# Packing two samples into each Gram product of a recommendation tower (Trainium2, one core)

## The chip, the cores and the metric

The kernel runs on one core of one Trainium2 chip. The metric is the device time of that core in microseconds; smaller is better. Engines are named as in the profile: PE (TensorE), PEld (its weight loads), DVE (VectorE), ACT (ScalarE), POOL (GpSimd), SP (SyncE).

## What is computed

```python
e = jnp.stack([tbl_0[ids[:, 0]], ..., tbl_25[ids[:, 25]]], axis=1)   # 2048 samples, 26 tables, 128 wide
all_emb = jnp.concatenate([r_bottom_output[:, None, :], e], axis=1)  # 27 vectors for each sample
gram = jnp.einsum('bfd,bgd->bfg', all_emb, all_emb)
z = gram[:, _TRIU_I, _TRIU_J]                                        # 351 pairs for each sample
h = jnp.concatenate([z, r_bottom_output], axis=1)
h = jnp.maximum(h @ W_top1 + b_top1, 0.0)                            # 479 -> 512
h = jnp.maximum(h @ W_top2 + b_top2, 0.0)                            # 512 -> 256
y = h @ W_top3                                                       # 256 -> 1
```

Everything is float32. For each of the 2048 samples a 27 by 27 Gram matrix is formed, and its upper triangle goes through three dense layers.

## The kernel before

The batch is cut into 16 tiles of 128 samples, and each tile into 4 blocks of 32 samples, so 64 blocks, numbered b. Every engine runs an order written out by hand, `step(b)` for b from 0 to 63, with semaphores between the engines.

**Embeddings come in two ways.** The rows of the 16 largest tables, and in some tiles of 4 more, are gathered by POOL with indirect DMAs (`pool.indirect_dma_start`, L274): 280 of them, four to a unit, 70 units in all. A unit goes to one of `RING` buffers of `X`, and POOL may start unit n when PE has transposed unit n - `RING`. PE transposes the unit into `xt_ps` (`transposes`, L285), and ACT (even units) or DVE (odd units) copies it into `XT`, which holds for each sample 27 columns of 128 values (`move_xt`, L426 and L430). The small "hot" tables are held on the chip, each split into three bf16 parts. DVE builds a one-hot matrix from the ids (`one_hot`, L450), PE multiplies (`lookups`, L320; 24 or 30 products for each table and pair of tiles, two buffers `hot_ps`), and ACT places the result in `XT` (`place_hot`, L577). Product group i+2 waits until `place_hot(i)` and `one_hot(i+2)` are done. Lookups of the next pair of tiles are spread over the blocks of this pair, 33 or 34 products in each of blocks 0 to 55, none in the last eight.

**Gram.** `gram(b)` (L302) makes one product for each sample: stationary 128 by 27, moving 128 by 26, float32, into one of four 32-column groups of the array, with the result at one of four 32-partition quarters of `gram_ps`. The trace has two records for each such product, so 64 for a block. After four blocks DVE turns the whole of `gram_ps` in 32 by 32 pieces into `Z` (`z_transpose`, L458), folds the triangle (`fold`, L466 and L471), and PE transposes it (`z_transposes`, L342) for the dense layers (`layer1` L359 and L362, `relu` L595, `layer2` L375, `layer3` L489 and L491), which trail by one to three tiles. PE's order in a step is: `transposes` of the next block, `lookup_slice`, `gram`, `mlp`.

**The start.** SP loads the hot tables in 20 pieces through four `stage` buffers. ACT and DVE split each in three (`split_first` L603, `split_rest` L500, `split_second` L610, `split_last` L507). Splits of the last four tables stand in steps 0 to 3. SP's later loads of ids (`load_high_ids`, L220) stand in its queue behind the pieces.

Of the kernel before, what the change touches and what calls it, by code (L numbers as in the profile page):

```python
# [5 lines left out]
P = 128  # L6
BATCH = 2048
TILES = BATCH // P
D = 128
TABLES = 26  # L10
SLOTS = TABLES + 1
PAD = 32
# [16 lines left out]
RING = 7  # L29
# [3 lines left out]
PIECES = 1  # L33
GROUPS_PER_BANK = 16
# [51 lines left out]
def build(nc, table, rows_in, hot_ids, hot_tables, bottom_t, w1, b1, w2, row_vecs, out):  # L86
# [9 lines left out]
    SLICES = PIECES * BLOCKS * 2  # L96

    with ExitStack() as ctx:
        def sb(name, shape, dt=fp32):
            return ctx.enter_context(nc.sbuf_tensor(name, shape, dt))  # L100
# [4 lines left out]
        def sem(name):  # L105
            return ctx.enter_context(nc.semaphore(name))
# [5 lines left out]
        XT = sb("XT", [P, XTILES, P, SLOTS])  # L112
# [3 lines left out]
        stage = [sb(f"stage{s}", [ROWS, PIECE_MAX * D]) for s in range(STAGES)]  # L116
        tab = [sb(f"tab{u}", [ROWS, PARTS, HC[u] * D], bf16) for u in range(HOT)]
        onehot = [sb(f"onehot{s}", [ROWS, HC_MAX, WIDE], bf16) for s in range(2)]
        bottomT = sb("bottomT", [P, TILES, P])
        Z = sb("Z", [P, NG, PAD])  # L120
        folded = sb("folded", [P, HALF + 1, NG])
        fill_mask = sb("fill_mask", [P, HALF - 1, HALF - 1])
        ZT = [sb(f"ZT{s}", [P, len(CHUNKS), 2, P]) for s in range(2)]
# [4 lines left out]
        h1T = sb("h1T", [P, C1, 2 * P])  # L128
# [37 lines left out]
        gram_full = sem("gram_full")  # L166
        z_ready = sem("z_ready")
# [27 lines left out]
        def ended(b):  # L195


            n = b // (2 * BLOCKS) + 1
            if n == GROUPS:
                return []  # L200
            per_block = PIECES * (b % (2 * BLOCKS))
            low = PRODUCTS[n][-1] * per_block // SLICES
            high = PRODUCTS[n][-1] * (per_block + PIECES) // SLICES
            return [FIRST[n] + u for u in range(HOTS[n]) if low < PRODUCTS[n][u + 1] <= high]
# [74 lines left out]
        def _(pe):  # L279
# [8 lines left out]
            def gram(b, piece):  # L288

                t, j = b // BLOCKS, b % BLOCKS  # L290
                if piece == 0:
                    for n in UNITS_OF[b]:
                        pe.wait_ge(xt_moved[n % 2], n // 2 + 1)
                    if j == 0:
                        pe.wait_ge(hot_placed, FIRST[t // 2 + 1])
                        pe.wait_ge(bottom_placed, t + 1)
                        wait(pe, z_ready, t)
                count = PAD // PIECES
                for pos in range(PAD * j + count * piece, PAD * j + count * (piece + 1)):
                    group, q = pos // 4, pos % 4  # L300
                    at = NG * (group % GROUPS_PER_BANK)
                    mm = pe.matmul(gram_ps[PAD * q:PAD * q + SLOTS, group // GROUPS_PER_BANK, at:at + NG],  # L302
                                   XT[:, t % XTILES, pos, :], XT[:, t % XTILES, pos, 1:SLOTS], start=True, stop=True)
                if piece == PIECES - 1:
                    mm.then_inc(gram_full, 1)
# [19 lines left out]
            def lookup_slice(b, s):  # L325

                n = b // (2 * BLOCKS) + 1
                if n < GROUPS:
                    k = PIECES * (b % (2 * BLOCKS)) + s
                    lookups(n, PRODUCTS[n][-1] * k // SLICES, PRODUCTS[n][-1] * (k + 1) // SLICES)  # L330

# [63 lines left out]
            def step(b):  # L395
                for n in UNITS_OF.get(b + 1, []):
                    transposes(n)
                for s in range(PIECES):
                    lookup_slice(b, s)
                    gram(b, s)  # L400
                mlp(b // BLOCKS, b % BLOCKS)
# [30 lines left out]

        @block.vector
        def _(dve):
# [19 lines left out]
            def z_transpose(t):  # L454

                dve.wait_ge(gram_full, BLOCKS * (t + 1))
                wait(dve, folded_all, t)
                dve.transpose(Z[:].rearrange("p g (b m) -> p g b m", b=2),  # L458
                              gram_ps[:, :, 0:NG * GROUPS_PER_BANK].rearrange("p b (m g) -> p g b m", g=NG)
                              ).then_inc(z_ready, 1)  # L460
# [76 lines left out]
            dve.memset(gram_ps[:], 0.0).then_inc(pads_zero, 1)  # L537
# [17 lines left out]
            for b in range(TILES * BLOCKS):  # L555
                step(b)
            z_transpose(TILES - 1)
# [7 lines left out]
        def _(act):  # L565
# [22 lines left out]
            def relu(g, c):  # L588

                tiles = JOBS[g]  # L590
                act.wait_ge(h1_full, C1 * g + (c + 1 if g == len(JOBS) - 1 else c - c % 2 + 2))
                if c == 0:
                    wait(act, h2_full, tiles[0] if len(tiles) == 2 else tiles[0] - 1)
                at = P * (tiles[0] % 2)
                act.activation(h1T[:, c, at:at + P * len(tiles)], h1_bank(g, c), ACT.Relu,  # L595
                               bias=b1_sb[:, c:c + 1]).then_inc(h1_moved, 1)
# [25 lines left out]
            def step(b):  # L622
# [89 lines left out]
```

## Time and profile before

| | |
|---|---|
| median of 3 runs (lowest, highest) | 417.62 us (416.07, 418.09) |
| the profiled execution | 417.1 us |
| its span | 415.3 us |
| granted clock of PE over the span | 0.996 |
| busy: PE, PEld | 382.2 us (92%), 328.0 us (79%) |
| busy: POOL, DVE, ACT | 305.8 us (74%), 193.2 us (47%), 109.2 us (26%) |

The span runs from the first to the last instruction, and 1.8 us lie around it. POOL's busy time leaves out what it spends between gathers. The ends of PE's records are modelled: a product's record lasts longer than the time until the next may start, so the pace is read from starts.

### The profile page before, as it was taken

The numbers are of one execution on the slowest core, as the hardware profiler recorded it, in microseconds if no ns is written. First come the engines' busy times: TensorE is split into PE (matmuls) and PEld (weight loads), VectorE is DVE, ScalarE is ACT, GpSimd is POOL, SyncE is SP. The second block draws the span as 40 slices with busy tenths as digits, with TensorE's granted clock in tenths as the row PEclk, the third lists the DMA queues.
The fourth block names the chain that finished last, engine by engine and source line by source line (L and its number), as shares of the span: only waits on it lengthen the run. The fifth ranks groups of instructions, "written<-read, shape, count | busy, mean of one in ns | idle before, by whom it ended". The sixth has DMA issues, their size and how long they took to land.

```text
span 415.3 us, 14512 instructions
## 1 busy us (share of the span) xinstructions
PE 382.2 (92%) x6640; PEld 328.0 (79%) x6640; DVE 193.2 (47%) x259; ACT 109.2 (26%) x196; POOL 305.8 (74%) x289
## 2 busy tenths in 40 slices
PE   0888969999999999998999999999999999998797
PEld 0677857888887888787887888878887888886586
DVE  6896767444443533353543535335434444413232
ACT  4564733212121222121121122211221131211211
POOL 6777778777777777777777777777777777777600
PEclk9999989999999999999999999999999999999999
DMA  5585681212112122112112121122231111112200
GB/s 174 164 260 187 173 293 41 74 51 77 54 46 57 51 83 84 47 52 81 51 52 79 54 78 53 47 58 54 77 85 46 54 52 47 46 52 54 60 2 1
DMA packets 15211, 32.70 MB, mean 79 GB/s; under 512 B 5424, under 2 KB 5936, under 8 KB 14896
## 3 DMA queue, kind: packets, MB, share of 16 engines
q0 software_dynamic: 8960, 18.37, 16.3%
q1 hardware_dynamic: 6192, 13.43, 9.8%
q8 instruction: 52, 0.85, 0.8%
q14 instruction: 7, 0.06, 0.0%
HBM read 31.76 MB, written 0.01 MB: 77 GB/s over the span
## 4 chain that ended last, share of the span: by engine, by line
POOL 39%; PE 34%; issue 12%; DVE 8%; DMA 4%; ACT 2%; POOLq 0%; SPq 0%; ACTq 0%; DVEq 0%
POOL X L274 39%; PE hot_ps L320 19%; PE zh_ps L375 4%; PE gram_ps L302 3%; PE h_ps L362 3%; PE xt_ps L285 3%; DVE onehot L450 2%; DVE tab L507 2%; DMA ids_wide<-in_hot_ids_dram 2%; DVE stage L500 2%; PE h_ps L359 1%; DMA X<-in_table_dram,rows_sb 1%; ACT tab L610 1%; DMA stage<-in_hot_dram 1%; DMA rows_sb<-in_rows_dram 1%
## 5 line engine op out<-in xcount | busy, mean ns | idle before, releaser
L274 POOL DMA_INDIRECT X<-in_table_dram,rows_sb x280 | 304.5, 1087 | 86.8 <-issue 82.9
L320 PE MATMUL hot_ps<-onehot,tab 128*128 128x256 bf16 x1800 | 210.6, 275 | 18.5 <-ACT tab L610 11.3
L320 PEld LDWEIGHTS hot_ps<-onehot,tab 128*128 128x128 bf16 x1800 | 177.3, 99 | 41.5 <-issue 20.0
L450 DVE TENSOR_TENSOR onehot<-ids_wide,row_wide 128x2048 bf16<-128x2048 int16 (+1 forms) x68 | 90.8, 1336 | 118.5 <-PE hot_ps L320 110.7
L577 ACT COPY XT<-hot_ps 128x256 f32<-128x256 f32 x68 | 45.8, 673 | 94.0 <-PE hot_ps L320 93.9
L302 PEld LDWEIGHTS gram_ps<-XT 128*27 128x27 f32 x4096 | 44.4, 105 | 16.6 <-issue 14.5
L302 PE MATMUL gram_ps<-XT 128*27 128x26 f32 x4096 | 52.8, 192 | 1.6 <-DVE Z L458 0.9
L430 ACT COPY XT<-xt_ps 128x512 f32<-128x512 f32 x32 | 19.4, 605 | 116.8 <-PE xt_ps L285 116.8
L285 PE MATMUL xt_ps<-ident,X 128*128 128x128 f32 x280 | 42.5, 277 | 6.1 <-DMA X<-in_table_dram,rows_sb 6.1
L362 PE MATMUL h_ps<-ZT,w_sb 128*128 128x256 f32 (+3 forms) x198 | 45.1, 363 | 0.0
L285 PEld LDWEIGHTS xt_ps<-ident,X 128*128 128x128 f32 x280 | 33.0, 141 | 12.1 <-DMA X<-in_table_dram,rows_sb 7.9
L362 PEld LDWEIGHTS h_ps<-ZT,w_sb 128*128 128x128 f32 (+1 forms) x198 | 35.7, 191 | 4.3
L430 DVE COPY XT<-xt_ps 128x512 f32<-128x512 f32 x32 | 22.0, 687 | 33.3 <-PE xt_ps L285 33.3
L375 PE MATMUL zh_ps<-w_sb,h1T 128*128 128x256 f32 x128 | 31.6, 390 | 3.9 <-DVE h L489 3.9
L595 ACT ACTIVATE h1T<-h_ps,b_sb 128x256 f32<-128x256 f32 (+1 forms) x33 | 13.4, 455 | 62.3 <-PE h_ps L362 56.6
L375 PEld LDWEIGHTS zh_ps<-w_sb,h1T 128*128 128x128 f32 x128 | 23.0, 189 | 7.4 <-DVE h L489 4.7
L458 DVE STREAM_TRANSPOSE Z<-gram_ps 128x832 f32<-128x832 f32 x16 | 16.7, 1046 | 13.7 <-PE gram_ps L302 13.7
L480 DVE COPY ZT<-zh_ps 128x384 f32<-128x384 f32 x15 | 8.4, 557 | 29.6 <-PE zh_ps L342 29.6
L359 PE MATMUL h_ps<-bottomT,w_sb 128*128 128x256 f32 (+1 forms) x66 | 21.0, 400 | 0.1
L610 ACT CAST tab<-stage 128x512 bf16<-128x512 f32 (+1 forms) x20 | 13.4, 671 | 10.0 <-DVE stage L500 9.8
L603 ACT CAST tab<-stage 128x512 bf16<-128x512 f32 (+1 forms) x20 | 13.3, 687 | 9.3 <-DMA stage<-in_hot_dram 9.3
L500 DVE TENSOR_TENSOR stage<-stage,tab 128x512 f32<-128x512 f32 (+1 forms) x20 | 14.8, 756 | 0.6 <-ACT tab L603 0.6
(39 smaller groups left out, 93.5 us busy)
## 6 DMA issues: line engine op xcount, KB each, us to landing
X<-in_table_dram,rows_sb POOLq DMA_INDIRECT x280
ids_wide<-in_hot_ids_dram SPq DMA_DIRECT2D x13, 320.0 KB, 3.7
stage<-in_hot_dram SPq DMA_DIRECT2D x10, 320.0 KB, 3.7
stage<-in_hot_dram SPq DMA_DIRECT2D x10, 256.0 KB, 3.1
bottomT<-in_bottom_t_dram SPq DMA_DIRECT2D x1, 1024.0 KB, 7.0
w_sb<-in_w_dram SPq DMA_DIRECT2D x1, 1024.0 KB, 9.8
w_sb<-in_w_dram SPq DMA_DIRECT2D x1, 512.0 KB, 11.4
vec_sb<-in_vecs_dram SPq DMA_DIRECT2D x1, 256.0 KB, 11.4
```

Of the source, the lines that this page charges most:

```text
L274: pool.indirect_dma_start(X[:, n % RING, k, :], None, table, bass.IndirectOffsetOnAxis(idx[:, column:column + 1], 0)).then_inc(gathered[n ...
L285: mm = pe.transpose(xt_ps[n % 2][:, P * k:P * (k + 1)], X[:, n % RING, k, :], ident[:])
L302: mm = pe.matmul(gram_ps[PAD * q:PAD * q + SLOTS, group // GROUPS_PER_BANK, at:at + NG], XT[:, t % XTILES, pos, :], XT[:, t % XTILES, pos, ...
L320: mm = pe.matmul(hot_ps[i % 2][:, 0:WIDE], tab[u][:, part, D * c:D * (c + 1)], onehot[i % 2][:, c, :], start=(c == 0 and part == 0), stop= ...
L359: pe.matmul(h1_bank(g, c), w1_sb[:, len(CHUNKS), P * c:P * (c + 1)], bottomT[:, tiles[0]:tiles[0] + count, :], start=True, stop=False)
L362: mm = pe.matmul(h1_bank(g, c), w1_sb[0:k, j, P * c:P * (c + 1)], ZT[g % 2][0:k, j, 0:count, :], start=False, stop=(j == len(CHUNKS) - 1))
L375: mm = pe.matmul(zh_ps[:, 0:N2], h1T[:, c, P * (t % 2):P * (t % 2 + 1)], w2_sb[:, c, :], start=(c == 0), stop=(c == C1 - 1))
L430: copy(XT[:, t % XTILES, PAD * j:PAD * (j + 1), 0:ALWAYS].rearrange("d s (k f) -> d s k f", f=FOUR), xt_ps[b][:].rearrange("d (k s f) -> d ...
L450: dve.tensor_tensor(onehot[i % 2][:, 0:HC[u], :], ids_wide[:, u:u + 1, :].to_broadcast([ROWS, HC[u], WIDE]), row_wide[:, 0:HC[u], :], ALU. ...
L500: dve.tensor_tensor(part, part, tab[u][:, 0, at], ALU.subtract).then_inc(rest, 1)
L577: act.copy(XT[:, at:at + 2, :, hot_slot(u)], hot_ps[i % 2][:, 0:WIDE].rearrange("d (t s) -> d t s", t=2)).then_inc(hot_placed, 1)
L610: act.copy(tab[u][:, 1, at], stage[q % STAGES][:, 0:at.stop - at.start]).then_inc(part1, 1)
```

## The change

Two samples share one Gram product. Its stationary operand is 128 by 64 (two samples of 32 columns, the last 5 of each zero), its moving operand 128 by 52, and the result lies in one of two 64-partition halves. Each half holds four 32-row blocks: the two diagonal ones are wanted, the others are products between different samples. A block has 16 products instead of 32. `XT` gets 32 columns a sample instead of 27, and its padding is set to zero at the start instead of `gram_ps`. `gram_ps` is now two buffers by block. After every block ACT copies the diagonal blocks from `gram_ps` to `gram_sb` in SBUF with four copies (`keep_gram`); for the last block ACT makes two and DVE two. `z_transpose` reads `gram_sb` instead of `gram_ps`. `RING` is 6 instead of 7, and `h1T` and `ZT` lie in the space of the `stage` buffers, with one more wait (`part2`) in the first `relu`.

```diff
-RING = 7
+RING = 6
+PAIR = 2
+HALF_ROWS = PAIR * PAD
+GROUPS_PER_BLOCK = PAD // 4
-        XT = sb("XT", [P, XTILES, P, SLOTS])
+        XT = sb("XT", [P, XTILES, P, PAD])
+        gram_sb = sb("gram_sb", [P, NG, PAD])
...
-            def gram(b, piece):
+            def gram(b):
...
-                        wait(pe, z_ready, t)
-                count = PAD // PIECES
-                for pos in range(PAD * j + count * piece, PAD * j + count * (piece + 1)):
-                    group, q = pos // 4, pos % 4
-                    at = NG * (group % GROUPS_PER_BANK)
-                    mm = pe.matmul(gram_ps[PAD * q:PAD * q + SLOTS, group // GROUPS_PER_BANK, at:at + NG],
-                                   XT[:, t % XTILES, pos, :], XT[:, t % XTILES, pos, 1:SLOTS], start=True, stop=True)
+                wait(pe, gram_kept, b - 1)
+                for k in range(PAD // PAIR):
+                    pos, rows, at = PAD * j + PAIR * k, HALF_ROWS * (k % 2), PAIR * NG * (k // 2)
+                    pair = XT[:, t % XTILES, pos:pos + PAIR, :]
+                    mm = pe.matmul(gram_ps[rows:rows + HALF_ROWS, b % 2, at:at + PAIR * NG],
+                                   pair.rearrange("d s f -> d (s f)"), pair[:, :, 1:SLOTS], start=True, stop=True)
+                mm.then_inc(gram_full, 1)
...
+        def keep_gram(eng, copy, b, quadrants):
+            t, j = b // BLOCKS, b % BLOCKS
+            eng.wait_ge(gram_full, b + 1)
+            wait(eng, z_ready, t)
+            for q in quadrants:
+                rows = slice(PAD * q, PAD * (q + 1))
+                mine = slice(NG * (q % PAIR), NG * (q % PAIR + 1))
+                kept = copy(gram_sb[rows, :, GROUPS_PER_BLOCK * j:GROUPS_PER_BLOCK * (j + 1)].rearrange("p n g -> p g n"),
+                            gram_ps[rows, b % 2, 0:GROUPS_PER_BLOCK * PAIR * NG
+                                    ].rearrange("p (g n) -> p g n", n=PAIR * NG)[:, :, mine])
+            kept.then_inc(gram_kept, 1)
...
-                dve.wait_ge(gram_full, BLOCKS * (t + 1))
+                dve.wait_ge(gram_kept, BLOCKS * (t + 1) + (1 if t == TILES - 1 else 0))
                 wait(dve, folded_all, t)
-                dve.transpose(Z[:].rearrange("p g (b m) -> p g b m", b=2),
-                              gram_ps[:, :, 0:NG * GROUPS_PER_BANK].rearrange("p b (m g) -> p g b m", g=NG)
+                dve.transpose(Z[:].rearrange("p n m -> p (n m)"), gram_sb[:].rearrange("p n g -> p (n g)")
                               ).then_inc(z_ready, 1)
...
-            dve.memset(gram_ps[:], 0.0).then_inc(pads_zero, 1)
+            dve.memset(XT[:, :, :, SLOTS:PAD], 0.0).then_inc(pads_zero, 1)
...
+            keep_gram(dve, nc.vector.tensor_copy, TILES * BLOCKS - 1, (2, 3))
             z_transpose(TILES - 1)
...
+                if g == 0 and c == 0:
+                    act.wait_ge(part2, 2 * HOT)
...
+                keep_gram(act, nc.scalar.copy, b, (0, 1) if b == TILES * BLOCKS - 1 else (0, 1, 2, 3))
```

ACT's `keep_gram(b)` stands at the end of its step b, behind the splits of steps 0 to 3. Loops that ran over `PIECES` (1 before) lose that level, which changes nothing.

## Rows read from the trace of the kernel before

**Rows 1.** Page of the profile, part 1: busy time and share of the span.

```profile
PE 382.2 (92%) x6640; PEld 328.0 (79%) x6640; DVE 193.2 (47%) x259; ACT 109.2 (26%) x196; POOL 305.8 (74%) x289
```

**Rows 2.** Waits: who waited for whom; total us, times, longest us.

```profile
PE xt_ps L285 <- DMA X<-in_table_dram,rows_sb: 6.1, 5, 1.7
...
PE zh_ps L375 <- DVE h L489: 3.9, 6, 0.8
...
POOL X L274 <- PE xt_ps L285: 2.1, 7, 0.3
```

**Rows 3.** One line's instructions, L274: duration min/median/max ns, first and last start.

```profile
L274 POOL DMA_INDIRECT X<-in_table_dram,rows_sb x280: 941/947/2252, 4.0 to 392.6; - x140
```

**Rows 4.** Timeline, the stream's end: start us, us, engine, line, operation, idle before.

```profile
392.56 0.95 POOL L274 DMA_INDIRECT X<-in_table_dram,rows_sb  x1 [0.30 <-issue]
...
395.09 0.66 PE L285 MATMUL xt_ps<-ident,X 128*128 128x128 f32 x4 [1.48 <-DMA X<-in_table_dram,rows_sb]
```

**Rows 5.** Timeline of PE around the last lookups.

```profile
366.91 3.88 PE L320 MATMUL hot_ps<-onehot,tab 128*128 128x256 bf16 x34
...
381.42 0.65 PE L285 MATMUL xt_ps<-ident,X 128*128 128x128 f32 x4 [1.29 <-DMA X<-in_table_dram,rows_sb]
```

**Rows 6.** Groups by form: busy us, mean ns of one, idle before.

```profile
L274 POOL DMA_INDIRECT X<-in_table_dram,rows_sb x280 | 304.5, 1087 | 86.8 <-issue 82.9 <-PE xt_ps L285 2.1 <-DVE rows_sb L535 1.7
...
L302 PE MATMUL gram_ps<-XT 128*27 128x26 f32 x4096 | 52.8, 192 | 1.6 <-DVE Z L458 0.9 <-issue 0.4
...
L577 ACT COPY XT<-hot_ps 128x256 f32<-128x256 f32 x68 | 45.8, 673 | 94.0 <-PE hot_ps L320 93.9
L302 PEld LDWEIGHTS gram_ps<-XT 128*27 128x27 f32 x4096 | 44.4, 105 | 16.6 <-issue 14.5 <-ACT XT L430 0.4
...
L362 PEld LDWEIGHTS h_ps<-ZT,w_sb 128*128 128x128 f32 x132 | 23.9, 190 | 2.9
...
L430 ACT COPY XT<-xt_ps 128x512 f32<-128x512 f32 x32 | 19.4, 605 | 116.8 <-PE xt_ps L285 116.8
...
L362 PE MATMUL h_ps<-ZT,w_sb 128*128 128x128 f32 x20 | 3.0, 275 | 0.0
```

**Rows 7.** Timeline of PE: a Gram block, its follower, six products.

```profile
205.26 0.74 PE L302 MATMUL gram_ps<-XT 128*27 128x26 f32 x64
...
205.92 0.70 PE L359 MATMUL h_ps<-bottomT,w_sb 128*128 128x256 f32 x2
...
407.25 0.83 PE L362 MATMUL h_ps<-ZT,w_sb 128*128 128x128 f32 x6
```

**Rows 8.** Timeline of DVE and POOL, 199 to 212 us.

```profile
199.41 1.05 DVE L458 STREAM_TRANSPOSE Z<-gram_ps 128x832 f32<-128x832 f32 x1 [0.89 <-PE gram_ps L302]
...
199.64 0.95 POOL L274 DMA_INDIRECT X<-in_table_dram,rows_sb  x1 [0.30 <-issue]
...
209.70 1.49 DVE L450 TENSOR_TENSOR onehot<-ids_wide,row_wide 128x2560 bf16<-128x2560 int16 x1 [4.01 <-PE hot_ps L320]
...
209.79 2.23 POOL L274 DMA_INDIRECT X<-in_table_dram,rows_sb  x1 [0.30 <-issue]
```

**Rows 9.** Timeline, start of the kernel and the first four blocks.

```profile
3.89 0.91 DVE L537 MEMSET gram_ps<- 128x1024 f32 x1 [0.21 <-issue]
...
48.46 0.43 SPq L220 DMA_DIRECT2D ids_wide<-in_hot_ids_dram  x1
...
57.96 1.46 ACT L610 CAST tab<-stage 128x640 bf16<-128x640 f32 x2 [6.68 <-DVE stage L500]
...
60.09 0.98 PEld L302 LDWEIGHTS gram_ps<-XT 128*27 128x27 f32 x64 [0.41 <-ACT XT L430]
```

**Rows 10.** Timeline, tail.

```profile
400.97 1.04 DVE L458 STREAM_TRANSPOSE Z<-gram_ps 128x832 f32<-128x832 f32 x1
...
402.57 0.35 DVE L471 COPY_PREDICATED folded<-fill_mask,Z 128x144 f32<-128x144 int32 x1
...
404.52 0.49 PE L342 MATMUL xt_ps<-ident,folded 128*128 128x128 f32 x3
```

More of the change, by code:

```diff
@@ L32 @@
 STAGES = 4
-PIECES = 1
-GROUPS_PER_BANK = 16
+PAIR = 2
+HALF_ROWS = PAIR * PAD
+GROUPS_PER_BLOCK = PAD // 4
 CHUNKS = [min(P, PAIRS - P * c) for c in range(-(-PAIRS // P))]
@@ L95, in build @@
     PRODUCTS = [[PARTS * sum(HC[:u]) for u in range(h + 1)] for h in HOTS]
-    SLICES = PIECES * BLOCKS * 2
+    SLICES = BLOCKS * 2
     with ExitStack() as ctx:
@@ L115, in build @@
         row_wide = sb("row_wide", [P, HC_MAX, WIDE], i16)
-        stage = [sb(f"stage{s}", [ROWS, PIECE_MAX * D]) for s in range(STAGES)]
+        stage_sb = sb("stage_sb", [ROWS, STAGES * PIECE_MAX * D])
+        stage = [stage_sb[:, PIECE_MAX * D * s:PIECE_MAX * D * (s + 1)] for s in range(STAGES)]
         tab = [sb(f"tab{u}", [ROWS, PARTS, HC[u] * D], bf16) for u in range(HOT)]
@@ L122, in build @@
         fill_mask = sb("fill_mask", [P, HALF - 1, HALF - 1])
-        ZT = [sb(f"ZT{s}", [P, len(CHUNKS), 2, P]) for s in range(2)]
         w1_sb = sb("w1_sb", [P, len(CHUNKS) + 1, N1])
@@ L127, in build @@
         vec_sb = sb("vec_sb", [P, 2, N2])
-        h1T = sb("h1T", [P, C1, 2 * P])
+        h1T = stage_sb[:, 0:C1 * 2 * P].rearrange("p (c s) -> p c s", c=C1)
+        zt_at = [C1 * 2 * P + len(CHUNKS) * 2 * P * s for s in range(3)]
+        ZT = [stage_sb[:, zt_at[s]:zt_at[s + 1]].rearrange("p (c t s) -> p c t s", t=2, s=P) for s in range(2)]
         h2 = sb("h2", [P, N2])
@@ L166, in build @@
         gram_full = sem("gram_full")
+        gram_kept = sem("gram_kept")
         z_ready = sem("z_ready")
@@ L200, in ended @@
                 return []
-            per_block = PIECES * (b % (2 * BLOCKS))
-            low = PRODUCTS[n][-1] * per_block // SLICES
-            high = PRODUCTS[n][-1] * (per_block + PIECES) // SLICES
+            low = PRODUCTS[n][-1] * (b % SLICES) // SLICES
+            high = PRODUCTS[n][-1] * (b % SLICES + 1) // SLICES
             return [FIRST[n] + u for u in range(HOTS[n]) if low < PRODUCTS[n][u + 1] <= high]
@@ L286, in transposes @@
                 mm.then_inc(xt_full, 1)
-            def gram(b, piece):
+            def gram(b):
                 t, j = b // BLOCKS, b % BLOCKS
[L291 to L296, printed above, removed]
-                        wait(pe, z_ready, t)
-                count = PAD // PIECES
-                for pos in range(PAD * j + count * piece, PAD * j + count * (piece + 1)):
-                    group, q = pos // 4, pos % 4
-                    at = NG * (group % GROUPS_PER_BANK)
-                    mm = pe.matmul(gram_ps[PAD * q:PAD * q + SLOTS, group // GROUPS_PER_BANK, at:at + NG],
-                                   XT[:, t % XTILES, pos, :], XT[:, t % XTILES, pos, 1:SLOTS], start=True, stop=True)
-                if piece == PIECES - 1:
-                    mm.then_inc(gram_full, 1)
+                for n in UNITS_OF[b]:
+                    pe.wait_ge(xt_moved[n % 2], n // 2 + 1)
+                if j == 0:
+                    pe.wait_ge(hot_placed, FIRST[t // 2 + 1])
+                    pe.wait_ge(bottom_placed, t + 1)
+                wait(pe, gram_kept, b - 1)
[5 more added lines that the diff above has]
+                mm.then_inc(gram_full, 1)
             def lookups(n, begin, end):
@@ L323, in lookups, with lookup_slice @@
                         mm.then_inc(hot_full, 1)
-            def lookup_slice(b, s):
+            def lookup_slice(b):
                 n = b // (2 * BLOCKS) + 1
                 if n < GROUPS:
-                    k = PIECES * (b % (2 * BLOCKS)) + s
+                    k = b % SLICES
                     lookups(n, PRODUCTS[n][-1] * k // SLICES, PRODUCTS[n][-1] * (k + 1) // SLICES)
@@ L397, in step @@
                     transposes(n)
-                for s in range(PIECES):
-                    lookup_slice(b, s)
-                    gram(b, s)
+                lookup_slice(b)
+                gram(b)
                 mlp(b // BLOCKS, b % BLOCKS)
```

## The prediction

> **What bounds the kernel now.** I read the page first. It shows PE busy for 92% of the span and no other engine above 74% [rows 1], which invites the reading that every nanosecond taken off PE is a nanosecond off the time. The waits and the timelines say that there are two bounds side by side.
>
> The first is POOL. Its 280 gathers start at 4.0 us and the last one at 392.6 us [rows 3], one after the other: all the idle time ahead of a gather is 86.8 us [rows 6], about 0.3 us for each, and the seven that the profile puts down to PE's transposes are no longer than 0.3 us either [rows 2]. So the ring of buffers has never held POOL back. The stream costs (392.6 - 4.0) / 279 = 1.39 us a gather whatever PE does. When the last gather has landed, PE transposes at 395.09, having waited 1.48 us for it [rows 4], and 20.2 us of Gram, dense layers and output follow until the span ends. A quicker PE cannot bring that gather forward.
>
> The second is PE. In 380 us it waits only five times for gathers, 6.1 us in total [rows 2]. One of them (1.4 us) is in the middle; the others come after the last lookups (366.91 + 3.88 = 370.8), beginning at 381.42 [rows 5]. Up to there PE is the one that is late, and after it, with no lookups left, it catches up. So a PE that loses a little before 380 us takes it from these 6.1 us; what it loses beyond them is added to the time. The change is judged by this asymmetry: a gain on PE is worth almost nothing, a loss of more than 6 us is paid.
>
> **The change, part by part.**
>
> *Gram products.* A block now is 64 records. Their starts are (0.74 - 0.187) / 63 = 8.8 ns apart with a record of 187 ns, and the next work on PE starts at 205.92, 0.66 us after the block began at 205.26 [rows 7]. Four column groups take turns, so one group gets a new record every 35 ns. The mean block is dearer than this one: 52.8 / 64 = 0.825 us busy [rows 6], less the 0.08 us by which a modelled end overlaps the next start, is 0.745 us.
>
> What does a record of the new form need? Six float32 products of 128 moving columns take (0.83 - 0.275) / 5 = 111 ns each [rows 6, 7], so 0.87 ns a column at most; I take 0.83. A record of 52 columns streams for 43 ns, against 22 ns for 26. The weight load's record grows from 105 ns at 27 columns to 190 ns at 128 [rows 6], 0.84 ns a column, so 64 columns need 54 ns. Only two groups take turns now, so a block is 16 rounds with two records in each. If the load hides under the other record's stream, as in the run of six just named where a load of 108 ns and a stream of 107 ns share 111 ns, a round lies between 43 ns (stream) and 54 ns (load). With the 0.12 us that the block of before spends beyond its paced starts (0.66 - 0.55, rounded up for the longer last record), the block costs 0.81 us by the one and 0.98 us by the other. I take the middle, 0.90, as nothing says which of the two ends a round. That is 0.155 us more than 0.745. The halved count of instructions brings nothing here if a round is bound by columns, since the columns streamed by one half (16 x 2 x 26) are twice those streamed by one quarter before. Over the 62 blocks ahead of the last gather this is +9.6 us, with +4.3 and +14.6 as ends. The six waits of layer 2 for DVE (3.9 us, [rows 2]) start later by as much as the Gram block is longer, and give 0.9 back.
>
> The Trainium skill (TensorE: Matmul & The Clock Gate, Part 3, "The mechanism") holds that a weight load overlaps products in flight only where the row groups differ; all loads here use all rows. By that rule load and stream would add up, 97 ns a round. The trace disagrees: 111 ns for load and stream of the full array, and 35 ns a round before where the sum would be 44. That by which it would come out is a rival below.
>
> *ACT's copies.* Four more copies a block, each from PSUM with 26 x 8 = 208 elements, every element written to a place of its own, 128 bytes from the last. The nearest row is `place_hot`, 256 elements with such writes, 673 ns; a copy with runs of four, 512 elements, takes 605 ns [rows 6]. At 0.83 ns an element the latter has 0.18 us fixed, so a scattered element costs (0.673 - 0.18) / 256 = 1.93 ns. A new copy is 0.18 + 208 x 1.93 = 0.58 us by the scattered price, 0.35 by the dense one. I take 0.58: 2.3 us a block (1.4 as the low end), 148 us in all. ACT then has 257 us, 62% of the span, so it isn't the bound by its total. In the steady part `place_hot` stands behind the copies. It is needed two lookups later, that is at least 24 products of 0.11 us after the lookup that it empties. After a Gram block followed by dense work (1.9 us on PE) the copies are covered. In the 14 steps of blocks 0 and 1 of even tiles there is nearly none: copies 2.3, a move 0.6 and a placement 0.67 end 3.6 us after the block, and the buffer can be wanted at 0.5 + 2.7 = 3.2 us. That is a stall of up to 0.4 us where a lookup ends right at the start of the slice, 0.1 on average: +1.5 us (0 to 7).
>
> *The start.* ACT's copies are now between the splits. `keep_gram(0)` stands ahead of step 1's splits and delays them by what isn't idle, about 1.1 us; SP's load of the ids at 48.46 stands behind those pieces and moves by the same [rows 9]. `keep_gram(2)` follows the split that ends at 59.4, ahead of the move for which the Gram block at 60.09 already waits 0.41 us [rows 9]: +2.2 us. The memset writes 4 x 128 x 5 = 2560 elements instead of 1024, at 0.89 ns (912 / 1024, [rows 9]) 2.3 instead of 0.9 us, on DVE, ahead of the first split: +1.4. Together +4.7 us on PE (+1.5 if the copies have the low price and the memset is hidden behind the loading). POOL has no part in it.
>
> *The rest.* The wait of `gram` for `gram_kept` is for the block before the last, over 5 us back: 0, covered by a whole step of lookups; without that cover it would be the 2.3 us of copies. `z_transpose` starts later by the copies, 2.3 us, and DVE's next move and one-hot queue behind it; the dense work that follows on PE at tile boundaries hides it, else up to 0.5 us for each of 15, in the 0 to 7 above. Reading SBUF, it keeps its 1.05 us. A ring of 6: POOL was never held with 7, and holding it only matters once PE is the late one: 0. The aliasing's wait on `part2` is for the splits, done before tile 3: 0.
>
> One thing could slow POOL. A gather that starts inside a one-hot lasts until it ends: 2.23 us instead of 0.95, where the one-hot has two operands in SBUF; the gather inside `z_transpose`, read from PSUM, took 0.95 [rows 8]. Of the stream's 304.5 us busy, 304.5 - 280 x 0.944 = 40 us are such holding [rows 3, 6]. Were `z_transpose` from SBUF to hold gathers too, 16 of them at 0.6 us would add 10 us to POOL (0 if not). I take 0, as it has one input like the PSUM form. The Trainium skill (SBUF — State Buffer, "Who interferes with whom") says that a DVE instruction with at most one SBUF input outside the two-port modes doesn't contend with GpSimd; no row here shows that for a transpose from SBUF.
>
> *The tail.* Two Gram blocks lie behind the last gather, +0.3. The last `z_transpose` began at 400.97 and the fold ended at 402.92, while PE came to it at 404.52 [rows 10]. Two copies on ACT and two on DVE (1.2 us with the wait) use most of these 1.6 us: +0.2.
>
> **The sum.** Start 4.7 + Gram 9.6 - 0.9 + stalls 1.5 = 14.9 us on PE ahead of the last gather, less the 6.1 us of gather waits = 8.8, + tail 0.5 = +9.3 us. On the profiled 417.1 us that is 426.4; the median of runs is 0.5 higher, so 427. This case's own range is 418.5 (stream price, cheap copies) to 434.
>
> **Rivals.**
> 1. *The gain that goes nowhere* (no change). If a new record costs no more to issue than an old one, 8.8 ns, a block takes 32 x 8.8 + 0.12 = 0.40 us and PE wins 0.345 x 62 = 21 us. For it: records issued at 8.8 ns look like an issue limit. Against: 52 columns cannot stream in two times 8.8 ns by any row. POOL's stream holds the end: about 418. It also holds for any block under about 0.8 us with cheap copies.
> 2. *The round doubles* with the columns, 70 ns, as if load and stream partly added in one group: block 16 x 0.070 + 0.12 = 1.24 us, +0.5 x 62 = 31, of which 10 are counted already, so +21 more: 448. Full addition, 97 ns by the skill's rule, gives 1.67 us a block, about 470.
> 3. *ACT decides.* If writes 128 bytes apart cost twice those of `place_hot` (108 apart), a copy takes 1.0 us, four 4 us, and each of the 14 open steps stalls 1.5 us, the start 3.5 more: 427 + 24 = 451. It decides from about 0.7 us a copy.
> 4. *Faster*: one-hots that clash less with gathers. With a quick PE (block under 0.67 us) that waits for each unit, one-hots fall in a fixed place against the gathers; if this halved the 0.6 us that one of 68 one-hots now costs the stream, POOL would end up to 20 us sooner, with PE following for about half of it: 407. It needs rival 1's cheap record first.
>
> **How the numbers follow.** Forecast 0.50; rival 1 0.21; rival 2 0.14 with full addition 0.03 more; rival 3 0.06; rival 4 0.06. A measurement here tells 0.5% (2.1 us) from no change. Of the forecast's case about 0.04 lies within that of before. So slower 0.69, same 0.25, faster 0.06. The range of 416 to 448 leaves out rival 4, full addition and most of rival 3, about 0.15.
>
> **What would show it.** L302 with 2048 records, and a block of 0.8 to 1.0 us until PE's next work; ACT with four copies a block of 0.5 to 0.6 us; fewer or no waits of PE for gathers, and waits of POOL for `xt_full` longer than 0.3 us, since PE is now late; the Gram block of b = 3 near 65 us instead of 60. The prediction is wrong if a block comes out below 0.7 us, since then POOL's last gather stays near 392.6 and so does the time, or if ACT's copies are over 0.7 us.

## The result: 3.2% slower, and the profile after

| | before | changed |
|---|---|---|
| median of 10 runs | 417.72 us | 430.73 us |
| lowest, highest | 416.07, 419.15 | 429.59, 432.28 |
| profiled span | 415.3 us | 429.5 us |

The ratio is 1.032, with a 95% interval of 1.029 to 1.034. The forecast of 427 us with a range of 416 to 448 named the direction, the bound and most of the terms. It took too little for the Gram block and too much for the start and for stalls behind ACT's copies.

The page of the changed kernel, part 1, to be read beside [rows 1]:

```profile
PE 399.8 (93%) x4592; PEld 348.1 (81%) x4592; DVE 195.2 (45%) x261; ACT 233.6 (54%) x450; POOL 311.6 (73%) x289
```

PE has 2048 records fewer, which is 1024 products of two records each, and is busy for 17.6 us more. ACT has more than doubled.

The groups by form (busy us, mean ns of one, idle before):

```profile
L278 POOL DMA_INDIRECT X<-in_table_dram,rows_sb x280 | 310.3, 1108 | 86.8 <-issue 83.5 <-DVE rows_sb L548 1.7 <-PE xt_ps L289 1.5
...
L442 ACT COPY gram_sb<-gram_ps 32x208 f32<-32x208 f32 x254 | 130.1, 512 | 99.1 <-PE gram_ps L304 93.0 <-issue 3.1 <-DVE Z L472 0.8
L304 PE MATMUL gram_ps<-XT 128*64 128x52 f32 x2048 | 73.1, 223 | 0.3 <-ACT XT L430 0.3
L304 PEld LDWEIGHTS gram_ps<-XT 128*64 128x64 f32 x2048 | 64.9, 138 | 13.6 <-issue 13.0 <-ACT XT L430 0.5 <-DVE XT L430 0.2
...
L591 ACT COPY XT<-hot_ps 128x256 f32<-128x256 f32 x68 | 41.9, 619 | 55.4 <-PE hot_ps L321 54.9
...
L472 DVE STREAM_TRANSPOSE Z<-gram_sb 128x832 f32<-128x832 f32 x16 | 16.7, 1045 | 40.0 <-ACT gram_sb L442 40.0
```

Against [rows 6], the Gram products went from 52.8 to 73.1 us of modelled busy time, and the load's record from 105 to 138 ns. ACT's new copies take 512 ns each, 130 us in all. POOL's stream took 310.3 us busy instead of 304.5.

PE's timeline, one Gram block with what follows it, and the end of the lookups:

```profile
207.26 1.14 PE L304 MATMUL gram_ps<-XT 128*64 128x52 f32 x32
...
208.33 0.70 PE L360 MATMUL h_ps<-bottomT,w_sb 128*128 128x256 f32 x2
...
383.99 3.88 PE L321 MATMUL hot_ps<-onehot,tab 128*128 128x256 bf16 x34
387.80 1.14 PE L304 MATMUL gram_ps<-XT 128*64 128x52 f32 x32
...
405.03 0.60 PE L289 MATMUL xt_ps<-ident,X 128*128 128x128 f32 x4
...
409.29 1.14 PE L304 MATMUL gram_ps<-XT 128*64 128x52 f32 x32
```

A block lasts 208.33 - 207.26 = 1.07 us until PE's next work, where the fast one of [rows 7] lasted 0.66 and the mean one 0.745 by the prediction's estimate. Starts in the trace give a mean of 0.77 before: blocks 0 to 61 took 47.9 us there and 67.0 us in the changed kernel. Starts of records are (1.14 - 0.223) / 31 = 29.6 ns apart, a round of 59 ns. At 405.03 and before, transposes no longer carry a wait for a gather, as they did in [rows 4, 5].

Waits in the changed kernel (total us, times, longest us), behind one line of the kernel before:

```profile
PE hot_ps L320 <- ACT XT L577: 3.5, 4, 1.0
```

```profile
POOL X L278 <- issue: 83.5, 274, 0.3
...
PE zh_ps L376 <- DVE h L502: 3.1, 6, 0.6
...
PE hot_ps L321 <- ACT XT L591: 2.9, 2, 1.7
...
POOL X L278 <- PE xt_ps L289: 1.5, 5, 0.3
```

There is no row of PE waiting for a gather, against 6.1 us in [rows 2]. The chain of work that ended last, by engine (page, part 4), says the same. Before and changed:

```profile
POOL 39%; PE 34%; issue 12%; DVE 8%; DMA 4%; ACT 2%; POOLq 0%; SPq 0%; ACTq 0%; DVEq 0%
```

```profile
PE 82%; DVE 6%; ACT 4%; DMA 4%; issue 3%; SPq 0%; DVEq 0%
```

POOL is no longer on it, and PE's own work is most of it.

The 14.2 us between the two spans, by stretches that end at the same piece of work in both timelines:

| stretch | before | changed | difference |
|---|---|---|---|
| start to Gram block 4 | 66.47 | 67.57 | +1.1 |
| to the end of the last lookups | 304.32 | 320.30 | +16.0 |
| to Gram block 62, behind the last gather | 24.89 | 21.42 | -3.5 |
| to the end | 19.6 | 20.2 | +0.6 |

The second row is the Gram blocks: 51 of them lie in it, and by their starts they took 39.4 us before and 55.0 us changed, +15.6. The rest nearly cancels: one new wait of 2.5 us for a one-hot, against 1.4 us of gather wait and 0.8 us of layer 2's waits that are gone. In the third, 4.7 us of waits for gathers are gone, and seven Gram blocks cost 2.2 us more.

### The profile page after: what moved, and what is told of

Read it like the earlier page. It is cut to its first block, busy times and chain, and to the rows that moved or that the text cites. A ratio compares the mean times of both kernels' runs of the same rounds, so it can differ in the third digit from the quotient of the medians.

```text
span 429.5 us, 10781 instructions
## 1 busy us (share of the span) xinstructions
PE 399.8 (93%) x4592; PEld 348.1 (81%) x4592; DVE 195.2 (45%) x261; ACT 233.6 (54%) x450; POOL 311.6 (73%) x289
## 3 DMA queue, kind: packets, MB, share of 16 engines
q0 software_dynamic: 8960, 18.37, 15.6%
## 4 chain that ended last, share of the span: by engine, by line
PE 82%; DVE 6%; ACT 4%; DMA 4%; issue 3%; SPq 0%; DVEq 0%
PE hot_ps L321 40%; PE gram_ps L304 13%; PE h_ps L363 9%; PE zh_ps L376 7%; PE xt_ps L289 6%; PE h_ps L360 4%; DMA stage_sb<-in_hot_dram 2%; DVE stage_sb L513 2%; DMA ids_wide<-in_hot_ids_dram 2%; ACT gram_sb L442 2%; PE zh_ps L343 2%; DVE onehot L464 2%; ACT tab L626 1%; DVE tab L520 1%; DVE h L502 1%
## 5 line engine op out<-in xcount | busy, mean ns | idle before, releaser
L278 POOL DMA_INDIRECT X<-in_table_dram,rows_sb x280 | 310.3, 1108 | 86.8 <-issue 83.5
L442 ACT COPY gram_sb<-gram_ps 32x208 f32<-32x208 f32 x254 | 130.1, 512 | 99.1 <-PE gram_ps L304 93.0
L304 PEld LDWEIGHTS gram_ps<-XT 128*64 128x64 f32 x2048 | 64.9, 138 | 13.6 <-issue 13.0
L304 PE MATMUL gram_ps<-XT 128*64 128x52 f32 x2048 | 73.1, 223 | 0.3 <-ACT XT L430 0.3
L363 PE MATMUL h_ps<-stage_sb,w_sb 128*128 128x256 f32 (+3 forms) x198 | 45.1, 363 | 0.0
L363 PEld LDWEIGHTS h_ps<-stage_sb,w_sb 128*128 128x128 f32 (+1 forms) x198 | 35.7, 191 | 4.3
L472 DVE STREAM_TRANSPOSE Z<-gram_sb 128x832 f32<-128x832 f32 x16 | 16.7, 1045 | 40.0 <-ACT gram_sb L442 40.0
L376 PE MATMUL zh_ps<-w_sb,stage_sb 128*128 128x256 f32 x128 | 31.6, 390 | 3.1 <-DVE h L502 3.1
L376 PEld LDWEIGHTS zh_ps<-w_sb,stage_sb 128*128 128x128 f32 x128 | 23.0, 189 | 6.8 <-DVE h L502 3.9
L619 ACT CAST tab<-stage_sb 128x512 bf16<-128x512 f32 (+1 forms) x20 | 13.1, 679 | 10.6 <-DMA stage_sb<-in_hot_dram 10.6
L611 ACT ACTIVATE stage_sb<-h_ps,b_sb 128x256 f32<-128x256 f32 (+1 forms) x33 | 13.4, 455 | 8.2 <-PE h_ps L363 5.4
L626 ACT CAST tab<-stage_sb 128x512 bf16<-128x512 f32 (+1 forms) x20 | 13.4, 671 | 7.9 <-DVE stage_sb L513 7.8
```

Source lines behind the costliest of these rows:

```text
L278: pool.indirect_dma_start(X[:, n % RING, k, :], None, table, bass.IndirectOffsetOnAxis(idx[:, column:column + 1], 0)).then_inc(gathered[n ...
L304: mm = pe.matmul(gram_ps[rows:rows + HALF_ROWS, b % 2, at:at + PAIR * NG], pair.rearrange("d s f -> d (s f)"), pair[:, :, 1:SLOTS], start= ...
L363: mm = pe.matmul(h1_bank(g, c), w1_sb[0:k, j, P * c:P * (c + 1)], ZT[g % 2][0:k, j, 0:count, :], start=False, stop=(j == len(CHUNKS) - 1))
L376: mm = pe.matmul(zh_ps[:, 0:N2], h1T[:, c, P * (t % 2):P * (t % 2 + 1)], w2_sb[:, c, :], start=(c == 0), stop=(c == C1 - 1))
L442: kept = copy(gram_sb[rows, :, GROUPS_PER_BLOCK * j:GROUPS_PER_BLOCK * (j + 1)].rearrange("p n g -> p g n"), gram_ps[rows, b % 2, 0:GROUPS ...
L626: act.copy(tab[u][:, 1, at], stage[q % STAGES][:, 0:at.stop - at.start]).then_inc(part1, 1)
```

## Experiments

Ratios are against the kernel before, run on the same chip. Its medians in the groups of runs were 417.6 to 418.0 us.

### Which part of a product ends a round

```diff
-                    pos, rows, at = PAD * j + PAIR * k, HALF_ROWS * (k % 2), PAIR * NG * (k // 2)
+                    pos, rows, at = PAD * j + PAIR * k, HALF_ROWS * (k % 2 if j < 3 else 0), PAIR * NG * (k // 2)
...
+                    still = (pair.rearrange("d s f -> d (s f)"), pair.rearrange("d s f -> d (s f)"), pair.rearrange("d s f -> d (s f)")[:, 0:40],
+                             pair.rearrange("d s f -> d (s f)"))[j]
+                    moving = XT[:, t % XTILES, pos, 1:SLOTS] if j == 1 else pair[:, :, 1:SLOTS]
+                    high, wide = (64, 64, 40, 64)[j], (2 * NG, NG, 2 * NG, 2 * NG)[j]
+                    mm = pe.matmul(gram_ps[rows:rows + high, b % 2, at:at + wide], still, moving,
+                                   start=True, stop=True)
```

> The changed kernel with four forms of Gram product, one for each block of a tile (stationary x moving columns; results of the Gram blocks are left incomplete): block 0 is 64 x 52 in two halves as in the change, block 1 is 64 x 26 in two halves, block 2 is 40 x 52 in two halves, block 3 is 64 x 52 in one half only. 16 products, 32 records each. Theory L (a round of one half ends with its weight load, about 54 ns plus 5): starts of records 29.6 ns apart in block 0, the same 29.6 in block 1, 24 in block 2 (43 ns of stream plus 5, for a round of 48). Theory S (a round ends with the stream of the moving columns, 59 ns for 52): 29.6, about 15, 29.6. Theory A (load and stream partly add up): both forms fall, to about 22 to 25. If the two halves really work at the same time, block 3 is twice as dear, 59 ns a record (theories L, S and A alike); if they take turns, it stays at 29.6.

> Four more forms (results left incomplete again): block 0 is 32 x 52 in column groups 0 and 2, block 1 is 32 x 52 in all four groups, block 2 is 27 x 26 (the form of the kernel before) in groups 0 and 2 only, block 3 is 40 x 26 in two halves. Theory L: 24 ns a record in block 0 (stream 43 plus 5, halved), 12 in block 1, 19.5 in block 3 (load 34 plus 5, halved). Theory S: 29.6, 14.8, 15. For the kernel before: if its 8.8 ns a record is a limit of issue, block 2 shows 8.8 to 14 ns a record with two groups; if it is a group's own 35 ns, block 2 shows 17.5.

The second run has the same kind of edit with its own four forms. Both also set `gram_ps` to zero at the start. PE's timelines, one block of each form in the order of the expectations, first run and then second:

```profile
302.82 1.14 PE L308 MATMUL gram_ps<-XT 128*64 128x52 f32 x32
...
306.55 1.12 PE L308 MATMUL gram_ps<-XT 128*64 128x26 f32 x32
...
310.58 0.93 PE L308 MATMUL gram_ps<-XT 128*40 128x52 f32 x32
...
315.89 2.07 PE L308 MATMUL gram_ps<-XT 128*64 128x52 f32 x32
```

```profile
301.05 0.93 PE L310 MATMUL gram_ps<-XT 128*32 128x52 f32 x32
...
306.35 0.57 PE L310 MATMUL gram_ps<-XT 128*32 128x52 f32 x32
...
311.57 0.63 PE L310 MATMUL gram_ps<-XT 128*27 128x26 f32 x32
...
317.00 0.80 PE L310 MATMUL gram_ps<-XT 128*40 128x26 f32 x32
```

Each block has 32 records. With the mean record of each form from the groups (223, 219, 210, 223; 210, 210, 188 and 199 ns), the distance between starts is (duration - record) / 31:

| stationary x moving | groups or halves in turn | ns between starts | ns for a round |
|---|---|---|---|
| 64 x 52 (the change) | 2 | 29.6 | 59 |
| 64 x 26 | 2 | 29.1 | 58 |
| 40 x 52 | 2 | 23.2 | 46 |
| 64 x 52 | 1 | 59.6 | 60 |
| 32 x 52 | 2 | 23.2 | 46 |
| 32 x 52 | 4 | 11.6 | 46 |
| 27 x 26 (as before) | 2 | 14.2 | 28 |
| 40 x 26 | 2 | 19.4 | 39 |

Theory L holds, and the others fall. Its 5 ns beyond the load came from the changed kernel's 59 ns; the other forms are its test. Halving the moving columns leaves the round at 58 ns, and cutting the stationary ones to 40 brings it down. Where the load decides, a round is 0.81 ns for each stationary column ((58.2 - 38.8) / 24) plus 6.4 ns; for 27 columns that gives 28.3 ns, and 28.4 was measured. Where the stream decides, it is 46 ns for 52 columns, with 32 as with 40 stationary ones. A round is the longer of the two. The Trainium skill (TensorE: Matmul & The Clock Gate, "LDWEIGHTS (loading the stationary operand)") gives the load as the columns divided by 1.2 in ns; the slope of 0.81 ns a column agrees. It is also near the 0.84 ns a column by which the prediction saw the load's record grow, which is why the round is put down to the load; no run here changes the load without changing the number of result rows with it. The two halves do work at the same time: one alone needs twice as long for each record, 59.6 ns.

The form of before has a round of 28 ns of its own, but with four groups in turn its records were 8.8 ns apart, 35 ns a round [rows 7]. Their own rounds would allow 7 ns a record (28.4 / 4). So before, the four groups were bound by how fast records start and not by load or stream.

### The new layout with the old product

`z_transpose` reads `gram_ps` again, the copies go, and the padding of `XT` isn't zeroed:

```diff
-                for k in range(PAD // PAIR):
...
+                for pos in range(PAD * j, PAD * (j + 1)):
+                    group, q = pos // 4, pos % 4
+                    at = NG * (group % GROUPS_PER_BANK)
+                    mm = pe.matmul(gram_ps[PAD * q:PAD * q + SLOTS, group // GROUPS_PER_BANK, at:at + NG],
+                                   XT[:, t % XTILES, pos, 0:SLOTS], XT[:, t % XTILES, pos, 1:SLOTS],
+                                   start=True, stop=True)
```

> The changed kernel's layout (samples 32 columns apart, ring of 6, h1T and ZT in the space of the stages) with the Gram products of before (27 x 26, four groups) and z_transpose from gram_ps, no copies. Main theory (the added time is PE's in the Gram block, the layout costs nothing): Gram blocks of 0.66 to 0.75 us until PE's next work, time within 0.5% of before, 416 to 419 us; perhaps 1 to 2 us less, as place_hot takes 619 ns instead of 673. Rival (the new stride or the ring of 6 carries part of the loss): 420 us or more.

Measured: 417.36 us, ratio 0.999 (0.997 to 1.001). The stride of 32, the ring of 6 and the shared space cost nothing. `place_hot` fell to 621 ns, and that gave nothing either. All the loss is in the product, the copies and what comes with them.

### The second bound

```diff
-                for k in range(PAD // PAIR):
+                for k in range(4):
```

`gram_ps` is set to zero at the start as well, about 0.9 us on DVE.

> The changed kernel with 4 instead of 16 products in a Gram block, so that most of the Gram results are left out; the copies, waits and the rest stay. A block takes about 0.3 us instead of 1.07 on PE, 48 us less over the 62 blocks ahead of the last gather. Theory of two bounds: POOL's stream of gathers, which ends at 399 us in the changed kernel, holds the end, so the time is 417 to 424 us and PE waits for gathers again. Rival (PE alone is the bound): about 383 us.

Measured: 420.87 us, ratio 1.009 (1.005 to 1.012). With three quarters of the Gram products gone, the kernel is still slower than before. Its waits (total us, times, longest us) and POOL's line (duration min/median/max ns, first and last start):

```profile
PE xt_ps L289 <- DMA X<-in_table_dram,rows_sb: 15.6, 9, 3.2
```

```profile
L278 POOL DMA_INDIRECT X<-in_table_dram,rows_sb x280: 940/945/2352, 4.0 to 396.7; - x140
```

PE is 33 us less busy than in the changed kernel (366.8 against 399.8), waits 15.6 us for gathers, and ends with them: the last gather starts at 396.7, and 22.4 us follow it in a span of 419.1. Before it was 392.6 and 22.7. The rival with PE as the only bound (383 us) falls. This is the asymmetry on which the prediction rested.

### Everything but the product form

```diff
-                for k in range(PAD // PAIR):
...
+                for k in range(PAD):
+                    pos, rows, at = PAD * j + k, PAD * (k % 4), NG * (k // 4)
+                    mm = pe.matmul(gram_ps[rows:rows + SLOTS, b % 2, at:at + NG], XT[:, t % XTILES, pos, 0:SLOTS],
+                                   XT[:, t % XTILES, pos, 1:SLOTS], start=True, stop=True)
...
-                mine = slice(NG * (q % PAIR), NG * (q % PAIR + 1))
...
+                            gram_ps[rows, b % 2, 0:GROUPS_PER_BLOCK * NG].rearrange("p (g n) -> p g n", n=NG))
```

> The changed kernel with everything but the product form: copies by ACT, double-buffered results, zeroed padding, ring of 6, and the products of before (27 x 26 in four groups). Main theory (product form is the whole loss): the Gram block takes 0.66 to 0.75 us and the time is 417.5 to 421 us, the few us over before being the later start and a POOL stream held a little longer. Rival (copies or waits carry a third or more of the 13 us): 422 us or more.

Measured: 420.62 us, ratio 1.007 (1.005 to 1.009), inside the main theory's band. So with all else in place the product form adds 10 us, and the copies with double buffering and the padding add 3 to the kernel before. The parts hold in this order only: once PE is the bound, what delays POOL is hidden. This run also keeps the zeroing of `gram_ps` beside that of the padding, so PE starts at 14.02 us, 1.1 us later than in the changed kernel. The 3 us are seen in POOL's stream: the gathers were busy for 307.8 us instead of 304.5, and the last one starts 3.3 us later than in [rows 3]:

```profile
L278 POOL DMA_INDIRECT X<-in_table_dram,rows_sb x280: 941/947/2347, 4.0 to 395.9; - x140
```

### How much of that is the start

```diff
             dve.memset(gram_ps[:], 0.0).then_inc(pads_zero, 1)
+            dve.memset(XT[:, :, :, SLOTS:PAD], 0.0).then_inc(pads_zero, 1)
```

This is added to the run with the new layout and the old product.

> The run with the old Gram products in the new layout (417.4 us), plus the zeroing of the padding of XT on DVE at the start (2.2 us, beside the one of gram_ps). It asks how much of the 3 us that the run with the old product and ACT's copies lies above before is this start. Theory start: PE begins 2 us later, but POOL's stream sets the end, so the time rises only by what the stream is held at the start, under 1 us: 417 to 418.5 us, and the last gather starts near 393. Rival (the start passes on in full): 419.5 us or more, last gather near 395.

Measured: 418.51 us, ratio 1.002 (0.999 to 1.004), which is as the theory had it for the time. But the last gather starts at 394.8, near the rival's 395, with 306.7 us of busy time, in a profiled run of 419.4 us. The traces show where along the stream the delay arises. Start of a gather in us, and the gathers over 1.0 us that lie mostly beside a one-hot, with their time beyond 0.945 us each:

| run | 41st gather | 61st | 151st | last | held beside one-hots |
|---|---|---|---|---|---|
| before | 63.4 | 93.8 | 217.3 | 392.6 | 49, 29.6 us |
| new layout, old product | 63.7 | 94.0 | 217.6 | 392.9 | 50, 30.1 us |
| the same with the padding zeroed | 63.3 | 94.9 | 219.5 | 394.8 | 52, 32.2 us |
| everything but the product form | 64.1 | 95.2 | 220.7 | 395.9 | 55, 35.1 us |
| changed | 63.8 | 95.1 | 220.1 | 398.4 | 60, 37.3 us |

At the 41st gather all are within 0.8 us of each other, so the stream isn't held at the start, and neither theory has the place right. The delay arises behind it, mainly between the 61st and the 151st gather, and goes with gathers that are held beside more one-hots. A zeroing at the start could act there by shifting the one-hots against the gathers; no run isolates that.

### ACT's copies

```diff
-                keep_gram(act, nc.scalar.copy, b, (0, 1) if b == TILES * BLOCKS - 1 else (0, 1, 2, 3))
+                keep_gram(act, nc.scalar.copy, b, (0, 1) if b == TILES * BLOCKS - 1 else (3,))
```

> The changed kernel with one copy by ACT for a block instead of four (three quarters of the Gram results are left out; gram_sb is zeroed at the start, 0.9 us on DVE). Main theory (the copies are off the path but for the first blocks, the loss is the Gram block on PE): 429 to 431 us, at most 2 us under the changed kernel. Rival (ACT's 130 us of copies hold placements and one-hots back): 3 us or more faster, below 427.7 us.

Measured: 429.25 us, ratio 1.028 (1.024 to 1.033), which overlaps with the changed kernel's 1.029 to 1.034. Taking 97 us of copies off ACT brings 1.5 us between the medians, which the intervals don't tell from nothing, and all four runs (428.6 us and more) lie above the 427.7 us below which the rival (3 us or more) was to be found. The main theory holds, with its exception for the first blocks: the changed kernel makes PE wait 2.5 us for a one-hot at 73 us, and the same wait is 0.3 us here.

### Filling the waits for the last gathers

If POOL sets the end before, work that PE leaves for after the last gather can be done while it waits. In the kernel before:

```diff
+LATE = 59
...
             def step(b):
-                for n in UNITS_OF.get(b + 1, []):
-                    transposes(n)
+                late = b >= LATE
+                if not late:
+                    for n in UNITS_OF.get(b + 1, []):
+                        transposes(n)
...
                 mlp(b // BLOCKS, b % BLOCKS)
+                if late:
+                    for n in UNITS_OF.get(b + 1, []):
+                        transposes(n)
```

> The kernel before, with PE's transposes of the next block's unit put behind the dense layers of the step from block 59 on, where PE waits for the last four gathers. Theory of two bounds: PE does the Gram block and dense work of step 62 (4.4 us) while it waits for the last gather instead of behind it; the last transposes then start at about 396.1 us instead of 395.09, the last Gram block at 397.7 instead of 400.06, and the time is 2 to 3 us less, about 415 us. Rival (the tail is held by the copies and folds behind the last block, not by PE's order): no change, 417.6 us.

Measured: 416.42 us over 12 runs, ratio 0.997 (0.995 to 0.999), so 1.2 us less than before: less than expected, but the only version faster than both kernels. PE's timeline shows the steps that were forecast:

```profile
396.09 0.60 PE L286 MATMUL xt_ps<-ident,X 128*128 128x128 f32 x4
397.48 0.74 PE L303 MATMUL gram_ps<-XT 128*27 128x26 f32 x64 [0.78 <-DVE XT L436]
```

The last Gram block stands at 397.48 instead of 400.06, and the profiled span was 412.5 us. This profile is of the fastest of the 12 runs, which go from 414.4 to 418.9. The three runs with a mean granted clock of 1.0 took 414.4 to 415.3 us, the other nine, at 0.991 to 0.996, took 415.4 us and more. In the kernel before, runs at 1.0 were no faster than the rest (417.3 to 417.8), so whether the clock is the reason is open, and with it why the median keeps only half of the gain.

The same order in the changed kernel:

> The changed kernel with the order of the run on late transposes. Here PE waits for no gather near the end, so nothing is there to be filled, and the move of the unit into XT (0.6 us and its latency) is laid open between transposes and Gram block in five steps, in part: no gain, 0 to 3 us slower than the changed kernel, 430 to 434 us. If the gain of the other run came from anything but gather waits, it would show here as well, as 2 us less.

Measured: 440.52 us, ratio 1.054 (1.050 to 1.058). The sign was expected and the size was not: 10 us worse than the change alone. PE's timeline and the windows (PE, PEld, DVE, ACT and POOL busy with counts, granted clock, DMA share, GB/s):

```profile
403.30 1.14 PE L305 MATMUL gram_ps<-XT 128*64 128x52 f32 x32 [0.68 <-ACT XT L435]
405.21 0.84 ACT L616 ACTIVATE stage_sb<-h_ps,b_sb 128x256 f32<-128x256 f32 x2
...
406.10 0.70 PE L361 MATMUL h_ps<-bottomT,w_sb 128*128 128x256 f32 x2 [1.66 <-ACT stage_sb L616]
...
406.64 2.68 PE L364 MATMUL h_ps<-stage_sb,w_sb 128*128 128x256 f32 x6
```

```profile
396.00:406.00 10.00, 7.65 (x116) 6.42 (x116) 1.41 (x3) 7.71 (x17) 1.39 (x2) 1.00 0.07 18
406.00:413.00 7.00, 6.12 (x50) 4.92 (x51) 2.09 (x5) 2.05 (x5) 0.00 (x0) 0.76 0.00 1
```

ACT works in order. The move of the unit now comes late, four copies stand behind it, and the `relu` that frees `h_ps` behind those, so PE waits 1.66 us for ACT at 406.10 and 1.75 us again two steps later. Here, with nothing else left for PE to do, the copies are on its path. On top, the granted clock falls after the wait: 0.76 on average between 406 and 413, so part of this stretch ran at 1.2 instead of 2.4 GHz, and a run of six products takes 2.68 us instead of 1.46.

## Why the prediction was right, and where a term was off

**The two bounds.** Right. With three quarters of the products gone the time stayed at 420.9, and the changed kernel has no wait for a gather left. The 6.1 us of waits were absorbed as said.

**The Gram block: the term that was mis-sized.** The prediction had a round between 43 ns (stream) and 54 ns (load) and took the middle, "as nothing says which of the two ends a round". The load does, and with about 5 ns on top: 59 ns. The block was 1.07 us instead of 0.90, and the 62 blocks took 19.1 us more by their starts, instead of 9.6. The mechanism (the longer of load and stream, the load hidden under the other record's stream only as far as it fits) was right; the estimate lacked the fixed part, and averaging two candidates for a maximum was wrong in itself: a maximum is at least its larger term.

**The start: too much, and part of it came later.** +4.7 us was forecast. Gram block 4 is 1.1 us later, but block 5 is 3.9 us later (75.60 instead of 71.65). Of this 1.5 us are the longer Gram blocks 0 to 4, so the start itself cost about 2.4 us. Its last part is a chain that the forecast had among the things that are hidden. ACT's copies of block 3 stand behind the splits of step 3 and begin 5 us after that block has ended; `z_transpose` waits for them, the one-hot stands behind it, and PE waits for the one-hot. DVE before, and then the changed kernel:

```profile
65.28 1.04 DVE L458 STREAM_TRANSPOSE Z<-gram_ps 128x832 f32<-128x832 f32 x1
...
66.83 1.47 DVE L450 TENSOR_TENSOR onehot<-ids_wide,row_wide 128x2560 bf16<-128x2560 int16 x1
```

```profile
67.72 2.09 ACT L442 COPY gram_sb<-gram_ps 32x208 f32<-32x208 f32 x4
...
69.84 1.04 DVE L472 STREAM_TRANSPOSE Z<-gram_sb 128x832 f32<-128x832 f32 x1 [1.17 <-ACT gram_sb L442]
...
71.38 1.47 DVE L464 TENSOR_TENSOR onehot<-ids_wide,row_wide 128x2560 bf16<-128x2560 int16 x1
...
73.11 2.56 PE L321 MATMUL hot_ps<-onehot,tab 128*128 128x256 bf16 x22 [2.50 <-DVE onehot L464]
```

PE did begin 1.6 us later (12.90 instead of 11.29, waiting for ACT), and SP's load moved from 48.46 to 50.88. But waits that PE had anyway shrank: for one-hots 3.7 to 2.1 us ahead of 67 us, and 0.9 us for `z_transpose`. The kernel before also had a slow stretch there that the changed one has not. Behind a wait of 3.43 us its granted clock went to the lower of the two levels for a while; the wait at the same place in the changed kernel was 2.09 us, and its clock stayed at 1.00. The same 15 lookups took 2.71 us before and 1.80 us after. The kernel before, with its windows (PE, PEld, DVE, ACT and POOL busy with counts, granted clock, DMA share, GB/s), and the changed one:

```profile
57.45 2.71 PE L320 MATMUL hot_ps<-onehot,tab 128*128 128x256 bf16 x15 [3.43 <-DVE onehot L450]
```

```profile
57.00:60.00 3.00, 2.55 (x15) 1.74 (x15) 2.94 (x5) 2.03 (x4) 2.39 (x3) 0.69 0.89 332
60.00:63.00 3.00, 3.00 (x80) 2.72 (x80) 3.00 (x5) 1.64 (x3) 2.69 (x2) 0.74 0.38 129
```

```profile
59.83 1.80 PE L321 MATMUL hot_ps<-onehot,tab 128*128 128x256 bf16 x15 [2.09 <-DVE onehot L464]
```

The three delays were added as if each had its own path, and nothing was set against them for what shrank.

**The stalls: not seen.** 1.5 us was forecast for placements behind the copies. PE's waits for `place_hot` were 3.5 us before and 2.9 us changed.

**How the errors added up.** PE came to Gram block 62 13.6 us later (409.29 instead of 395.68), where 14.9 - 6.1 = 8.8 was forecast. The Gram term was 9.5 us too small. The start and the stalls together were 4.7 us too large: 19.1 - 6.1 - 0.9 leaves 1.5 us for them, instead of 6.2. So it was partly luck that the forecast came within 4 us: two errors of opposite sign cancelled by half.

**ACT's copies.** 512 ns instead of 580, off the path as said, except once in the start and in the last experiment. The scattered writes 128 bytes apart are no dearer than those 108 apart: `place_hot` fell from 673 to 619 ns. Rival 3 rested on the opposite.

**Layer 2's waits**: 3.9 to 3.1 us, 0.8 less where 0.9 was forecast. **Tail**: +0.6 for +0.5. **Ring, aliasing**: 0, as said. The double buffer ended the one wait of 0.9 us for `z_transpose`.

**POOL.** "POOL has no part" was not quite so. Its stream ended 5.8 us later, hidden behind the late PE:

```profile
L278 POOL DMA_INDIRECT X<-in_table_dram,rows_sb x280: 941/947/2522, 4.0 to 398.4; - x140
```

The table above shows with what it goes: gathers held beside one-hots, 49 before and 60 after. The prediction read such a gather as lasting until the one-hot ends. In [rows 8] the one-hot ends at 211.19 and the gather at 212.02; the median of the 49 ends 0.82 us after its one-hot, so most of a gather's usual 0.945 us comes after it. `z_transpose` from SBUF is not the cause by itself: all 14 gathers that started inside it took 942 to 948 ns. DVE's and POOL's timeline of the changed kernel:

```profile
210.57 1.04 DVE L472 STREAM_TRANSPOSE Z<-gram_sb 128x832 f32<-128x832 f32 x1 [3.35 <-ACT gram_sb L442]
...
210.85 0.95 POOL L278 DMA_INDIRECT X<-in_table_dram,rows_sb  x1 [0.30 <-issue]
```

**The rivals.** The gain that goes nowhere needed a cheap record, and a record of 52 columns with a load of 64 costs 29.6 ns, not 8.8. The doubling of the round (70 ns) was as near as the forecast's 48.6 to the 59 ns measured, though not for its reason. Full addition (97 ns) is out: halving the stream changes 59 to 58. Clashes of gathers and one-hots became more frequent, not rarer.

## What to carry to other kernels

Fewer products are not less PE time: with column groups, multiply a group's round (the longer of its weight load and its stream) by the rounds, and compare with the rate at which records start. Packing two 27-column samples into one 64-column load more than doubled the load and halved the groups that share it. And before you trade engine time, ask which stream sets the end; here a gain on PE could bring next to nothing, and a loss beyond 6 us was paid in full.

## What was not expected of the hardware

- Float32 products of 52 or 26 columns in column groups follow round = max(0.81 ns x stationary columns + 6.4 ns, about 46 ns for 52 moving columns), with the forms tried within 1.5 ns of it.
- Blocks of the form before mostly take 0.67 to 0.92 us on PE, while the new form takes 1.07 us in nearly every block. In the slow blocks of the old form the extra time is one pause of 43 to 221 ns between two of the 64 records (604 ns in block 58); 27 of the 64 blocks have none over 40 ns. The blocks with a pause are largely the same ones in the run with the new layout. What makes it isn't shown.
- A wait of 1.7 us on PE, behind one of 0.7 us, was followed by a stretch at a mean granted clock of 0.76; in the kernel before, waits of 1.3 to 1.7 us between 380 and 396 us left it at 1.0, and the one of 3.43 us was followed by a low stretch.
